# A gather-and-attend kernel: VectorE's expert choice cut into segments behind single rows, and its indices made one head later

**Trace summary.** One profiled execution on the slowest core, in us unless ns is written; L12 is line 12 of the kernel. 1 busy time (PEld: TensorE's weight loads), 2 busy tenths in 40 slices (PEclk: granted clock), 3 DMA queues, 4 the chain that ended last, 5 costly groups with the idle time before them and its releaser, 6 DMA issues.

```text
span 2727.5 us, 38932 instructions
## 1 busy us (share of the span) xinstructions
PE 1938.7 (71%) x9094; PEld 1441.5 (53%) x9094; DVE 2130.5 (78%) x8152; ACT 1375.4 (50%) x3060; POOL 2021.7 (74%) x2056
## 2 busy tenths in 40 slices
PE   7677778777878888888645566656656677666676
PEld 5455556555656666666533444444444455454554
DVE  5888878878888888888777777777777777787774
ACT  5566566656566666666543333343333443444433
POOL 2777777777777777777777777777777777777774
PEclk8577777767777878888667777777878787788878
DMA  3333433333333343433333333333333333333332
GB/s 91 107 118 117 120 117 103 116 118 119 116 111 111 117 120 115 118 104 103 102 104 105 103 105 103 104 105 102 104 103 105 104 104 106 104 103 104 106 105 65
DMA packets 105737, 292.39 MB, mean 107 GB/s; under 512 B 33488, under 2 KB 37200, under 8 KB 103376
## 3 DMA queue, kind: packets, MB, share of 16 engines
q0 software_dynamic: 98304, 268.57, 34.0%
q1 hardware_dynamic: 6960, 21.59, 2.4%
q10 hardware_dynamic: 288, 0.28, 0.0%
HBM read 289.25 MB, written 1.05 MB: 106 GB/s over the span
## 4 chain that ended last, share of the span: by engine, by line
POOL 48%; issue 24%; PE 11%; DVE 6%; DMA 6%; ACT 4%; POOLq 1%; DVEq 0%; ACTq 0%; PEldq 0%
POOL rows L358 48%; DMA rows<-kv,idx 5%; PE p_c L837 3%; PE p_o L874 2%; PE p_x L799 1%; DVE acc_odd L1160 1%; PE p_s L863 1%; PE p_c L767 1%; DVE acc L1160 1%; PE p_s L830 1%; ACT pt L442 1%; PE p_s L831 0%; DVE max_half L1258 0%; DVE v L1115 0%; ACT k_t L448 0%
## 5 line engine op out<-in xcount | busy, mean ns | idle before, releaser
L358 POOL DMA_INDIRECT rows<-kv,idx x2048 | 2001.4, 977 | 652.7 <-issue 614.0
L874 PE MATMUL p_o<-pt,v 128*128 128x128 f32 x2560 | 504.2, 366 | 214.5 <-ACT pt L442 214.3
L1160 DVE SCALAR_TENSOR_TENSOR acc<-rows,wgt,acc 128x256 f32<-128x256 f32 x896 | 430.2, 480 | 222.5 <-DMA rows<-kv,idx 175.5
L1160 DVE SCALAR_TENSOR_TENSOR acc_odd<-rows,wgt,acc_odd 128x256 f32<-128x256 f32 x896 | 429.1, 479 | 216.0 <-DMA rows<-kv,idx 214.3
L874 PEld LDWEIGHTS p_o<-pt,v 128*128 128x128 f32 x2560 | 453.4, 269 | 265.6 <-ACT pt L442 265.6
L799 PE MATMUL p_x<-cst,prob 128*128 128x128 f32 x1280 | 268.6, 367 | 214.9 <-ACT prob L487 204.5
L863 PE MATMUL p_s<-k_t,q_t 128*128 128x512 f32 x640 | 389.4, 748 | 29.0 <-PE p_o L874 18.1
L442 ACT ACTIVATE pt<-p_x 128x512 f32<-128x512 f32 x560 | 317.9, 594 | 118.4 <-PE p_x L799 114.3
L799 PEld LDWEIGHTS p_x<-cst,prob 128*128 128x128 f32 x1280 | 213.1, 193 | 234.1 <-issue 132.5
L837 PEld LDWEIGHTS p_c<-k_t,pt 128*128 128x128 f32 x1920 | 306.8, 242 | 28.5 <-ACT pt L442 19.7
L837 PE MATMUL p_c<-k_t,pt 128*128 128x32 f32 x1920 | 301.0, 313 | 8.3 <-ACT pt L442 8.0
(11 more groups left out here) (180 smaller groups left out, 2774.4 us busy)
## 6 DMA issues: line engine op xcount, KB each, us to landing
rows<-kv,idx POOLq DMA_INDIRECT x2048, 2.8
v<-adj SPq DMA_DIRECT2D x16, 1024.0 KB, 5.0
out<-x SPq DMA_DIRECT2D x16, 64.0 KB
x<-x SPq DMA_DIRECT2D x2, 384.0 KB, 4.7
rows<-wqpk SPq DMA_DIRECT2D x1, 512.0 KB, 9.8
rows<-keys SPq DMA_DIRECT2D x1, 512.0 KB, 11.6
wq_s<-wq SPq DMA_DIRECT2D x1, 512.0 KB, 11.5
wo_s<-wo SPq DMA_DIRECT2D x1, 512.0 KB, 12.8
```

Source lines behind the costliest of these rows:

```text
L358: nc.gpsimd.indirect_dma_start(out=rows[:, k, :], out_offset=None, in_=kv, in_offset=bass.IndirectOffsetOnAxis(ap=idx[:, h, k:k + 1], axis=0),
L874: blocks(prob, 4 * chunks, lambda m, block_t: nc.tensor.matmul(p_o[:, 0:P], v[:, m, h % MH, :], block_t, start=(m == 0), stop=(m == 4 * ch ...
L1160: ins = nc.vector.scalar_tensor_tensor(to, rows[:, k, :], wgt[:, h, k:k + 1], to, ALU.mult, ALU.add)
```

**Starting point.**

- time, median of 3: 2721.82 us (2721.03 to 2723.03)
- the profiled execution: 2729.51 us, span 2727.5 us
- POOL busy: 2021.7 us (74%), 2001.4 us of it in 2048 indirect DMAs
- DVE busy: 2130.5 us (78%)
- PE busy: 1938.7 us (71%)
- ACT busy: 1375.4 us (50%)
- granted TensorE clock, mean: 0.772
- first indirect DMA issued at: 73.33 us
- last indirect DMA issued at: 2697.88 us

**Task.**

```python
x = x + gnn(layernorm(x), adj)               # 2048 rows of 128, 4 heads of masked softmax over adj
x = x + ffn(layernorm(x))
# ffn: 8 heads of 128; for each row and head 16 rows of two tables are gathered
sim = einsum('pbnhd,pkhd->pbnhk', q_pk, pk_keys)          # 2 halves x 128 keys
scores, idx = top_k(sim, 16)                              # 16 of each half
index = idx[0][..., :, None] + idx[1][..., None, :] * 128
score = scores[0][..., :, None] + scores[1][..., None, :]
final_scores, pk_idx = top_k(score, 16)                   # 16 of the pairs
ind = take_along_axis(index, pk_idx) + head * 16384
w = softmax(final_scores)
k = einsum('bnhk,bnhkd->bnhd', w, keys_table[ind])        # weighted sums of 16 gathered rows
v = einsum('bnhk,bnhkd->bnhd', w, values_table[ind])
out = causal_softmax(q @ k.T) @ v  ->  @ Wo               # 8 heads
```

**Patch.** DVE's two lumps become eleven pieces, each behind one row of `combine`. The pair choice of head h+2 still runs in head h, but the positions that it yields are copied by ACT at the end of head h, and the indices are made from them in head h+1, behind rows 5 to 8. So head h makes the indices of head h+1, the next one that POOL needs. ACT's normalising of the weights moves with them, and the prologue makes the indices of head 0 alone.

```diff
 # ACT, one head
-                    if first or h > 1:
-                        attend_copies(t, h - 2, chunks_of(first, h - 2), None if norm_now else between)
+                    if first or h > 1:
+                        attend_copies(t, h - 2, chunks_of(first, h - 2))
+                    if h < pieces:
+                        graph_exp(t, h)
+                    if h + 1 < pieces or pieces == MH:
+                        graph_relu(t, h + 1, (0, 1))
                     if norm_now:
                         sqrt_step()
-                    if h < pieces:
-                        graph_exp(t, h)
-                    if choose:
-                        weights(t, h + 2)
-                    if h + 1 < pieces or pieces == MH:
-                        graph_relu(t, h + 1, (0, 1))
+                    if h < MH - 1 or nxt:
+                        weights(t, h + 1)
...
+                    if choose:
+                        choice_copies(t, h + 2)
                     if h < MH - 1 or nxt:
                         start_sums(t, h + 1)
 # DVE, the new pieces (the same operations as in choose_a and choose_b)
+            def choose_place(h, f):
+                s = halves_of(h)
+                dve.wait_ge(dve_step, found[0][f])
+                mark(nc.vector.max_index(besti[:, f, 0:8], value[:, f, 0:8], s[f]))
+                found[1][f] = mark(nc.vector.match_replace(rest[:, f, :], value[:, f, 0:8], s[f], LOWEST))
+            def index_match(t, h):
+                dve.wait_ge(pos_ready, nth(t, h))
+                paired[0] = mark(nc.vector.tensor_tensor(hot[:], posx[:], iota[:], ALU.is_equal))
+            def index_pick(t, h):
+                dve.wait_ge(dve_step, paired[0])
+                paired[0] = mark(nc.vector.tensor_tensor(hot[:], hot[:], pidx[:].unsqueeze(1).to_broadcast([P, TOPK, NC]),
+                                                         ALU.mult))
+            def index_sum(t, h):
+                b, w = h % 2, h % MH
+                dve.wait_ge(wsum_ready, nth(t, h))
+                mark(nc.vector.reciprocal(wrec[:, b:b + 1], wsum[:, b:b + 1]))
+                dve.wait_ge(dve_step, paired[0])
+                with nc.allow_low_precision(reason="whole numbers below 2**14, one of them not zero"):
+                    paired[0] = mark(nc.vector.tensor_reduce(idx[:, w, :], hot[:], AX_X, ALU.add))
+            def index_end(t, h):
+                w = h % MH
+                dve.wait_ge(dve_step, paired[0])
+                nc.vector.tensor_scalar(idx[:, w, :], idx[:, w, :], float(w * NKEYS * NKEYS), None,
                                         ALU.add).then_inc(idx_ready, 1)
 # DVE, one head ("if choose", "if follow" and "if masks" left out)
-                    combine(t, h, range(2, 4))
-                        choose_a(t, h + 2, fill=True)       # with rows 4 to 7 inside
-                        graph_piece(t, h, (2, 3))
-                            combine(t, h, (7 + c,))         # rows 8 to 10, a quarter of the mask behind each
-                        choose_b(t, h + 2, fill=True)       # with rows 11 to 14 inside
+                    combine(t, h, (2,))
+                        choose_first(t, h + 2)
+                    combine(t, h, (3,))
+                        choose_place(h + 2, 0)
+                    combine(t, h, (4,))
+                        choose_place(h + 2, 1)
+                    combine(t, h, (5,))
+                        index_match(t, h + 1)
+                    combine(t, h, (6,))
+                        index_pick(t, h + 1)
+                    combine(t, h, (7,))
+                        index_sum(t, h + 1)
+                    combine(t, h, (8,))
+                        index_end(t, h + 1)
+                        choose_second(h + 2, 0)
+                        choose_second(h + 2, 1)
+                    combine(t, h, (9,))
+                        graph_piece(t, h, (2,))
+                    combine(t, h, (10,))
+                        graph_piece(t, h, (3,))
+                    combine(t, h, (11,))
+                        choose_place_second(h + 2, 0)
+                        choose_place_second(h + 2, 1)
+                        mask_quarter(g, int(h < GH), 0)
+                    combine(t, h, (12,))
+                        choose_pairs(h + 2)
+                        mask_quarter(g, int(h < GH), 1)
+                    combine(t, h, (13,))
+                        choose_top(h + 2)
+                        mask_quarter(g, int(h < GH), 2)
+                    combine(t, h, (14,))
+                        choose_low(t, h + 2)
+                        mask_quarter(g, int(h < GH), 3)
                     combine(t, h, (15,))
                     combine_end(t, h)
```

More of the change, by code:

```diff
@@ L488, in attend_exp, with attend_copies @@
                                          accum_out=psum_row[:, b, i:i + 1]).then_inc(aexp_ready, 1 if chunks > 1 else 2)
-            def attend_copies(t, h, chunks, between=None):
+            def attend_copies(t, h, chunks):
                 for g in range(chunks):
                     take_x()
-                    if g == min(2, chunks) - 1 and between:
-                        between()
                 act.wait_ge(ot_ready, nth(t, h))
@@ L593, in _ @@
             choice_copies(0, 1)
-            weights(0, 1)
             start_sums(0, 0)
@@ L620, in body @@
                         store_kv(t, h - 1, chunks_of(first, h - 1) - 1)
-                    def between():
-                        if choose:
-                            choice_copies(t, h + 2)
-                    if norm_now or not (first or h > 1):
-                        between()
-                    if first or h > 1:
-                        attend_copies(t, h - 2, chunks_of(first, h - 2), None if norm_now else between)
+                    if first or h > 1:
+                        attend_copies(t, h - 2, chunks_of(first, h - 2))
[3 more added lines that the diff above has]
+                        graph_relu(t, h + 1, (0, 1))
                     if norm_now:
                         sqrt_step()
-                    if h < pieces:
-                        graph_exp(t, h)
-                    if choose:
-                        weights(t, h + 2)
-                    if h + 1 < pieces or pieces == MH:
-                        graph_relu(t, h + 1, (0, 1))
+                    if h < MH - 1 or nxt:
+                        weights(t, h + 1)
                     if h == 0:
@@ L1170, in combine_end, with halves_of, choose_first @@
                 nc.vector.tensor_tensor(even, even, acc_odd[:, h % 2, :], ALU.add).then_inc(acc_ready, 1)
[L1172 to L1179, removed]
+            value, index = best[:, 0], best[:, 1]
+            found = [[None, None] for _ in range(3)]
+            paired = [None]
+            def halves_of(h):
+                return [sim[:, (h // 2) % 2, h % 2, half, :] for half in range(2)]
+            def choose_first(t, h):
                 if h % 2 == 0:
@@ L1183, in choose_a @@
                 dve.nop(nofuse=True)
-                s = [sim[:, (h // 2) % 2, h % 2, half, :] for half in range(2)]
-                value, index = best[:, 0], best[:, 1]
-                m = [mark(nc.vector.max(value[:, f, 0:8], s[f])) for f in range(2)]
+                s = halves_of(h)
                 for f in range(2):
-                    dve.wait_ge(dve_step, m[f])
-                    mark(nc.vector.max_index(besti[:, f, 0:8], value[:, f, 0:8], s[f]))
-                m = [mark(nc.vector.match_replace(rest[:, f, :], value[:, f, 0:8], s[f], LOWEST)) for f in range(2)]
@@ L1191, in choose_a @@
[L1191 to L1197, removed]
+                    found[0][f] = mark(nc.vector.max(value[:, f, 0:8], s[f]))
+            def choose_place(h, f):
+                s = halves_of(h)
+                dve.wait_ge(dve_step, found[0][f])
+                mark(nc.vector.max_index(besti[:, f, 0:8], value[:, f, 0:8], s[f]))
+                found[1][f] = mark(nc.vector.match_replace(rest[:, f, :], value[:, f, 0:8], s[f], LOWEST))
@@ L1198, in choose_a, with choose_second, choose_place_second, choose_pairs @@
+            def choose_second(h, f):
+                dve.wait_ge(dve_step, found[1][f])
+                found[2][f] = mark(nc.vector.max(value[:, f, 8:16], rest[:, f, :]))
+            def choose_place_second(h, f):
+                dve.wait_ge(dve_step, found[2][f])
+                found[2][f] = mark(nc.vector.max_index(besti[:, f, 8:16], value[:, f, 8:16], rest[:, f, :]))
+                if f and h % 2 == 1:
                     dve.sem_inc(sim_free, 1)
-                row(4)
-                dve.wait_ge(dve_step, m[1])
+            def choose_pairs(h):
+                dve.wait_ge(dve_step, found[2][1])
@@ L1201, in choose_a @@
                 mark(nc.vector.tensor_scalar(index[:, 0, :], besti[:, 0, :], 0.0, None, ALU.add))
-                last = mark(nc.vector.tensor_scalar(index[:, 1, :], besti[:, 1, :], float(NKEYS), None, ALU.mult))
-                row(5)
```

(113 more changed lines are left out.)

**Forecast.** POOL was taken to bound the kernel from first gather to last. Shorter DMAs were to save 13 us behind the graph stage and 9 us in it, 22 us in all, start and tail unchanged, giving 2700 us, between 2682 and 2717.

**Effect.** Run time went up by 0.65%.

The changed kernel takes 2738.95 us, the median of 5 runs (2733.43 to 2745.02), against 2721.63 us of the kernel before in the same session: a ratio of 1.0065, 95% interval 1.0049 to 1.0081. It is slower by 17 us.

A forecast was written before the change was run, and what follows sets the result against it.

The forecast's parts named there:

- That GpSimd bounds the kernel, and that only the length of its DMAs can move: First gather to last: POOL's 2048 indirect DMAs, busy 2001.4 us, set the time; about 70 us of stretching can move.
- Almost nothing is left that POOL spends waiting: POOL hardly waits for an index or free buffer, so taking waits from DVE cannot pay by itself.
- That a DVE operation right behind a row it waited for does no harm: DVE tensor operations stretch a DMA if they fall into its first half, not if they follow a just landed row.
- The size of that gain: Behind the graph stage: shorter DMAs take 0.2 us a head off, 13 us.
- DVE should stay caught up: Most pieces with the row's 0.4 us fit the 1.25 us between rows; in the graph stage 9 us are won.
- The way to a slower kernel: Graph stage, 64 heads: DVE lags, POOL stands 0.5 us each; 32 us lost, 2732 us; slower by over 0.2%: 0.05.

**Why the prediction was wrong.**

It forecast 2700 us, 22 us faster, with 5% for a slower kernel; the kernel takes 2738.95 us, 17 us slower (ratio 1.0065, 1.0049 to 1.0081).

**The main cause.** The change makes GpSimd's indirect DMAs longer, and these set the pace of the whole kernel. It puts DVE's index comparison and multiplication, two operations of 0.60 us each, at rows 5 to 8 of a head, where DVE is late in the 64 heads of the graph stage, and there they begin more often in the first part of a DMA and stretch it more: over all heads they began in the first 0.31 us of one 29 times before, for at most 0.22 us more on that DMA, and 45 times after, for up to 0.77 us. Stretch is what a DMA has above the 0.945 us of a quiet one. The graph stage grew from 1325.7 to 1342.9 us: 11.1 us of stretch (45.6 to 56.7) and 6.2 us of stops, that is of gaps between DMAs beyond the usual 0.30 us, 5.4 us of them at two waits for an index that was not ready. The DMAs on which one of the two operations lies account for all of the longer DMAs: their stretch in this stage rose from 14.3 to 26.2 us.

Four kernels show it from two sides. With ACT left alone and the two operations replaced by reductions of the same 0.60 us in the same places (the real indices are left out, so that the gathers read other rows) the kernel took 2725.11 us, 1.0002 of the kernel before, no DMA was over 1.4 us (43 in the changed kernel, 7 before), and that stretch was 4.8 us. With one more row addition between the two operations it took 2730.79 us, 1.0025, and that stretch was 17.2 us. With ACT's two steps put back in front (the sums started ahead of the copy of the positions, the square root ahead of the exponential) it took 2726.11 us, 1.0006; with this and the row more, 2716.55 us, 0.9980.

Two things stay open. The reductions were not tried in the kernel before, so how much of their gain undoes the loss, and how much goes beyond it, rests on the traces' account. And why a multiplication at the same place in a DMA costs more after the change than before is not known; that the two operations stand back to back does not explain it, since they were under 1 us apart in 52 of the 64 heads before and in 47 after.

TensorE's granted clock was a little lower in the changed kernel: 0.757 to 0.767 in its five runs, against 0.765 to 0.782 in the 38 runs of the kernel before that stood beside the experiments. It is not needed for the loss: at 0.760 to 0.771 the kernel with the reductions took no longer than the kernel before.

**That GpSimd bounds the kernel, and that only the length of its DMAs can move: right, but one-sided.** Its 2048 DMAs stayed back to back, and their length is where most of the change lies. "Almost nothing is left that POOL spends waiting" was true of the kernel before; the new order brought 5.4 us of such waits.

**That a DVE operation right behind a row it waited for does no harm: right.** In the changed kernel 117 comparisons and multiplications came right behind a row addition that DVE had waited for, and only one of them stretched the DMA in which it began by over 0.05 us; where the next row was waited for as well (98 times), the next DMA was never stretched by that much. The stretch behind the graph stage fell as forecast in direction. Where the step went wrong is in how often DVE would be in that position.

**The size of that gain: 13 us forecast, 5.9 us measured** (from the first DMA of head 64 to the end of the last, 1299.8 to 1293.9 us). The stretch of the DMAs on which the pair additions lie, which moved behind row 12, went from 7.5 us to 0.2, but that of the DMAs under the comparison and the multiplication went up from 4.4 to 8.2. Even there DVE had waited for the row ahead of the comparison a little less often: in 51 of 63 heads after, in 55 of 62 before.

**"DVE should stay caught up": this step failed, for the graph stage.** It forecast 9 us won; 17.2 were lost. It added up what DVE has to do per row (0.4 us for the row and a piece behind it against 1.25 us between DMAs) and left out what DVE has to wait for at the head's start, and what stands there already, the row maxima and the graph pieces. In heads 8 to 63 DVE added row 2 on average 6.4 us after the start of that row's DMA, against 4.0 us before, where a DMA takes 2.8 us from issue to landing. It waited 77.4 us for ACT's started sums (37.9 before), since ACT now copies the next positions ahead of them, and 27.5 us for the root of the graph's norm (0.5 before), since ACT now takes it after a 2 us exponential; in return the 39.0 us that it had waited for the copied positions went. The old order did the index work at rows 11 to 14, the new one does it at rows 5 to 8, and in this stage DVE makes up part of its lateness in the course of a head (6.4 us at row 2, 4.0 us at row 15 in the changed kernel). So the row just ahead of the comparison was added 5.3 us after the start of its DMA instead of 3.4 us, and DVE had waited for that row in 11 of the 64 heads instead of 30.

That ACT's two orders together cost some 16 us is shown by the kernel with both put back (2726.11 us, the waits 52 us instead of 105). By which way they cost it is shown only in part: the lateness at row 2 hardly fell (6.4 to 6.1 us), and the stretch under the two index operations fell by 2.8 us in the graph stage and 4.1 us behind it, of 12.6 us by which all DMAs together became shorter (2006.7 to 1994.1 us).

**The way to a slower kernel was named, but mis-sized.** The prediction had 32 us of stops for the index made one head ahead; 5.4 us came, at two waits for an index of 4.00 and 1.97 us (the usual gap of 0.30 us is in both). The larger loss came through the very stretching that the forecast expected to shrink. How the two hang together shows in the kernel with the reductions: its DMAs were 29.3 us shorter in sum (2006.7 to 1977.4 us), and 9.6 us of that came back as stops, because a faster GpSimd meets an index made by a DVE that is just as late.

The timed runs differ by 17.3 us and the profiled spans by 15.6, of which 5.2 us lie ahead of the first DMA, in an execution whose TensorE was granted half its clock from 33 to 40 us; so the account by stage holds for the profiled execution: without the 5.2 us it has 10.4 us of the 17.3, and where the rest lies is not shown.

**What to carry to other kernels.**

Where one engine's instructions set the pace and another engine's operations were seen to stretch them, ask of each such operation when it runs, not only how long: an operation that did no harm behind a row that its engine had waited for becomes costly where the engine is late and no longer waits. Budget a reordered program from where the engine really stands at each point, and follow the helper engine's order too, since an operation moved ahead of another one there delays what is behind it. And after removing a cost, look for where the time comes back: with the sums started ahead of the copy of the positions, one wait of DVE fell from 77.4 to 31.1 us, but those for the root and for TensorE's scores rose from 42.9 to 111.7 us together, and the kernel still took 2737.36 us.

**What the runs showed of the hardware.**

**Which operation it is decides, at equal length.** The 0.60 us comparisons and multiplications of two 16-bit tensors stretched DMAs by up to 0.78 us; reductions of 0.60 us, one 16-bit tensor in, left all DMAs under 1.4 us. The section "SBUF: two separate sides" of "SBUF — State Buffer" in the Trainium skill says that DVE and GpSimd share one pair of ports under an exclusive lock that the first comer holds for its whole instruction, and that a DVE operation with two SBUF inputs takes it only against a GpSimd operation that reads SBUF. If the indirect DMA, whose index tile lies in SBUF, is such an operation, then the two-tensor operations can block it and the one-tensor reductions can't; the traces agree as far as these two kinds go (43 DMAs of 1.4 us and more against none). They do not agree for the row additions, which have two SBUF tensors of 32-bit numbers as inputs: in the kernel before they are all that DVE runs during 258 of the DMAs, and 246 of these took 0.96 us or less. So two SBUF inputs are not enough to tell what stretches a DMA.

**The same operation at the same place costs 0.16 us or 0.68 us.** In the kernel before a multiplication begins 0.21 us into a DMA, 0.92 us behind the comparison, and the DMA takes 1.11 us (start, us, operation):

```profile
817.34 0.61 DVE L1237 TENSOR_TENSOR hot<-posx,iota 128x864 uint16<-128x864 uint16 x1 [2.22 <-ACT pidx L472]
817.86 0.48 DVE L1160 SCALAR_TENSOR_TENSOR acc_odd<-rows,wgt,acc_odd 128x256 f32<-128x256 f32 x1
818.05 1.11 POOL L358 DMA_INDIRECT rows<-kv,idx  x1 [0.30 <-issue]
818.26 0.60 DVE L1240 TENSOR_TENSOR hot<-hot,pidx 128x864 uint16<-128x864 uint16 x1
818.77 0.48 DVE L1160 SCALAR_TENSOR_TENSOR acc<-rows,wgt,acc 128x256 f32<-128x256 f32 x1
```

In the changed kernel a multiplication that begins 0.21 us into a DMA makes it 1.63 us long, and all 23 that begin between 0.15 and 0.30 us stretch it by 0.62 to 0.78 us, which is about what one more row addition (0.48 us) would add. Length and spacing of the operations are the same in the two examples. One thing that differs is which row's addition follows: row 12 before, row 7 now. With the multiplication a row later, and row 8 behind it, two that began 0.22 and 0.28 us into a DMA gave 1.12 and 1.18 us; but with ACT's order mended as well, three that began at 0.10 us gave a stretch of 0.58 us. So the follower alone is no rule, and what decides stays open. For the same reason the gain of the run with a row more (0.40%) can't be put down to the distance alone.
